# Retention and mixture-of-experts block: another order of VectorE's, TensorE's and GpSimd's work in the attention chunk

**Trace summary.** The page is one execution under the profiler, slowest core; times in us unless marked ns, Lnnn a source line. Parts: engine busy times, 40 slices in busy tenths (PEclk is TensorE's granted clock), DMA queues, the critical chain, the costliest instruction groups (busy, mean ns, idle before and its releaser), DMA issues.

```text
span 856.1 us, 16663 instructions
## 1 busy us (share of the span) xinstructions
PE 744.6 (87%) x5374; PEld 653.8 (76%) x5374; DVE 536.1 (63%) x1355; ACT 334.5 (39%) x674; POOL 548.1 (64%) x636
## 2 busy tenths in 40 slices
PE   4699699989999999998219999999999999999870
PEld 3588587878777778877218999999999999989760
DVE  6356477676677766777518566575757575663471
ACT  4244244344343434343304333343425243334392
POOL 4346466666776666765535676767677676767676
PEclk9899899999999999999559999999999999999995
DMA  8512523433222323221040425243342425323742
GB/s 234 189 32 55 138 61 46 62 51 61 61 55 50 49 61 61 55 49 41 25 150 10 136 45 147 44 134 58 64 134 46 132 43 141 50 44 50 232 196 75
DMA packets 55507, 72.10 MB, mean 84 GB/s; under 512 B 8095, under 2 KB 46751, under 8 KB 53281
## 3 DMA queue, kind: packets, MB, share of 16 engines
q1 hardware_dynamic: 41504, 53.60, 23.1%
q0 software_dynamic: 13952, 17.88, 11.8%
HBM read 49.24 MB, written 22.23 MB: 83 GB/s over the span
## 4 chain that ended last, share of the span: by engine, by line
PE 42%; POOL 17%; issue 14%; DVE 14%; DMA 6%; ACT 3%; SPq 3%; POOLq 1%; DVEq 0%; ACTq 0%
PE ps_h L1163 6%; PE ps_h L1164 6%; PE ps_h L1165 6%; PE ps_out L1163 6%; PE ps_out L1165 6%; PE ps_out L1164 6%; POOL srstd L908 6%; POOL slot_ids L898 3%; DMA xt_raw<-in_xT 2%; DVE normed L712 2%; DMA slot_ids<-token,slot 2%; PE ps_x L1173 2%; DVE zstat L738 1%; DVE z L735 1%; POOL qk L890 1%
## 5 line engine op out<-in xcount | busy, mean ns | idle before, releaser
L1117 ACT ACTIVATE hidden<-ps_h,b_all 128x512 f32<-128x512 f32 x128 | 88.1, 689 | 181.5 <-PE ps_h L1165 152.9
L1163 PE MATMUL ps_out<-w_hi,h_hi 128*128 128x256 f32 x512 | 144.5, 282 | 5.0 <-DVE h_lo L1249 5.0
L1164 PE MATMUL ps_out<-w_lo,h_hi 128*128 128x256 f32 x512 | 144.3, 282 | 0.0
L1165 PE MATMUL ps_out<-w_hi,h_lo 128*128 128x256 f32 x512 | 144.3, 282 | 0.0
L1397 POOL DMA_INDIRECT acc_rows<-rows_out,acc_at_u x56 | 94.1, 1681 | 47.4 <-POOL rows_out L1394 36.6
L1247 DVE CAST h_hi<-hidden 128x512 fp32r<-128x512 f32 x112 | 55.0, 491 | 104.2 <-ACT hidden L1117 103.7
L1249 DVE TENSOR_TENSOR h_lo<-hidden,h_hi 128x512 fp32r<-128x512 f32 x128 | 92.0, 719 | 25.8 <-ACT hidden L1117 21.9
L1163 PEld LDWEIGHTS ps_out<-w_hi,h_hi 128*128 128x128 f32 x512 | 97.2, 190 | 11.6 <-DVE h_lo L1249 6.2
L1163 PE MATMUL ps_h<-xg_hi,w_hi 128*128 128x512 f32 x256 | 104.3, 407 | 1.5 <-ACT hidden L1117 0.7
L1394 POOL TENSOR_SCALAR rows_out<-rows_out,share_u 128x256 f32<-128x256 f32 x56 | 85.6, 1529 | 27.7 <-DVE rows_out L1353 27.7
L1164 PE MATMUL ps_h<-xg_lo,w_hi 128*128 128x512 f32 x256 | 102.1, 399 | 0.0
(11 more groups left out here) (184 smaller groups left out, 1829.7 us busy)
## 6 DMA issues: line engine op xcount, KB each, us to landing
landing<-in_w1T SPq DMA_DIRECT2D x8, 1024.0 KB, 4.8
landing<-in_w SPq DMA_DIRECT2D x8, 1024.0 KB, 6.8
xt_raw<-in_xT SPq DMA_DIRECT2D x32, 128.0 KB, 5.3
x_tok<-in_xk SPq DMA_DIRECT2D x32, 128.0 KB, 5.3
x_again<-in_xT SPq DMA_DIRECT2D x32, 128.0 KB, 5.8
acc_rows<-x SPq DMA_DIRECT2D x32, 128.0 KB, 4.3
x_rows<-x SPq DMA_DIRECT2D x32, 128.0 KB, 4.8
acc_all<-acc_rows SPq DMA_DIRECT2D x8, 512.0 KB, 9.7
```

The source lines that it names most:

```text
L1117: act.activation(hidden[:, k % 2, :], ps_h[k % 2][:, :], ACT.Relu, bias=bias).then_inc(s["relu_done"], 1)
L1163: pe.matmul(out_, a_hi, b_hi, start=first, stop=False, skip_group_check=True)
L1164: pe.matmul(out_, a_hi, b_lo, start=False, stop=False, skip_group_check=True)
L1165: return pe.matmul(out_, a_lo, b_hi, start=False, stop=last, skip_group_check=True)
```

**Starting point.**

- time, median of 3 runs: 856.37 us (855.47 to 859.33)
- the profiled execution: 858.12 us, its span 856.1 us
- busy, TensorE matmul: 744.6 us (87%)
- busy, VectorE: 536.1 us (63%)
- busy, ScalarE: 334.5 us (39%)
- busy, GpSimd: 548.1 us (64%)
- chain that ended last: PE 42%, POOL 17%, issue 14%, DVE 14%, DMA 6%

**Computes.**

```python
def _layernorm(x, axis=-1, eps=1e-05):
    m = jnp.mean(x, axis=axis, keepdims=True)
    v = jnp.var(x, axis=axis, keepdims=True)
    return (x - m) / jnp.sqrt(v + eps)
...
            q, k, v = (qkv[..., :QK], qkv[..., QK:2 * QK], qkv[..., 2 * QK:])
            q, k = _xpos(q, k)
...
            retention = jnp.einsum('bhtd,bhsd->bhts', q, k) * scale * dm[None]
            out = jnp.einsum('bhts,bhsv->bhtv', retention, v)
...
            normed = ((x - mu) / jnp.sqrt(var + EPS)).reshape(Bsz, L, VD)
            gate = jax.nn.silu(hidden_states @ w_gated.T)
            y = gate * normed @ w_proj.T
...
        logits = xf @ gate_w.T
        scores = jax.nn.softmax(logits, axis=-1)
        topv, topi = jax.lax.top_k(scores, K)
        gates = topv / jnp.sum(topv, axis=-1, keepdims=True)
...
        h = jax.nn.relu(jnp.einsum('ecd,ehd->ech', de, fc1_w) + fc1_b)
        eo = jnp.einsum('ech,ehd->ecd', h, fc2_w) + fc2_b
        gathered = eo.reshape(E * cap, Dm)[flat_idx]
        out = jnp.sum(gathered * (gates * w)[:, :, None], axis=1)
...
    x = _layernorm(x + _L0_attn_ref(...), axis=-1)
    x = _layernorm(x + _L0_ffn_ref(...), axis=-1)
```

**Patch.** All edits are in the attention stage; no instruction is added to the arithmetic and none is taken away.

- VectorE: the routing of m2 (best two, index, choice, shift, spread) becomes that of m3 and moves from the end of the step to between the sums and the normalisation of m1; the slots of m3 become those of m4 and go with it. The new state and the probs of m0 now stand ahead of the row statistics of m2, and the state ahead of the probs.
- TensorE: the state product (ps_o, k_fade) moves ahead of the scores (ps_s).
- GpSimd: the root of the row statistics moves from before the decayed queries to after the scatter.
- ScalarE: the scaled rows x1 of m3 move from the start of the step to after the copy of the queries and keys.
- The stores of x1 in the queue of SyncE go from m2 to m3, and the second load of x waits for y of two chunks before.

```diff
--- before.py
+++ after.py
@@ -274,7 +274,7 @@
         ps_o = psum("ps_o", [P, 512])
         ps_y = psum("ps_y", [P, 512])
 
-        names = """const_in decay_in drow_out fades_in fade_set gw_in ids_set
+        names = """sp_held const_in decay_in drow_out fades_in fade_set gw_in ids_set
         centred drow_ready fixed small_set zero_set
         qk_done v_done g_done t_done s_done o_done u_done n_done y_done c_done gate_pe
         xhi_done v_out gate_done t_out square_done ghi_done gate_act
@@ -352,7 +352,7 @@
                 m = Chunk(b + 1, c)
                 if m.live and Chunk(b, c).live:
                     load_columns(m)
-                m = Chunk(b, c, 2)
+                m = Chunk(b, c, 3)
                 if m.live:
                     sp.wait_ge(s["x1_done"], m.n + 1)
                     sp.dma_start(acc_rows[bass.ds(m.n * P, P), :], x1[:, m.par, :]).then_inc(x1_saved[m.par], 16)
@@ -363,6 +363,7 @@
                 m = Chunk(b, c)
                 if m.live:
 
+                    hold(sp, s["y_done"], m.n - 1, s["sp_held"])
                     load_again(m)
                 if isinstance(b, int) and b == 1 and c == 0:
 
@@ -399,12 +400,6 @@
             act.wait_ge(s["small_set"], 3)
 
             def step(b, c):
-                m = Chunk(b, c, 3)
-                if m.live:
-                    act.wait_ge(s["zshift_done"], m.n + 1)
-                    need(act, x1_saved[m.par], m.uses() * 32)
-                    act.activation(x1[:, m.par, :], z[:, m.par, :], ACT.Identity, bias=zshift[:, m.par, :],
-                                   scale=zrstd[:, m.par, :]).then_inc(s["x1_done"], 1)
                 m = Chunk(b, c, 1)
                 if m.live:
                     act.wait_ge(s["o_done"], m.n + 1)
@@ -433,6 +428,12 @@
                         proj_out(0)
                     if isinstance(m.n, int) and m.n == 1:
                         proj_out(1)
+                m = Chunk(b, c, 3)
+                if m.live:
+                    act.wait_ge(s["zshift_done"], m.n + 1)
+                    need(act, x1_saved[m.par], m.uses() * 32)
+                    act.activation(x1[:, m.par, :], z[:, m.par, :], ACT.Identity, bias=zshift[:, m.par, :],
+                                   scale=zrstd[:, m.par, :]).then_inc(s["x1_done"], 1)
                 m = Chunk(b, c, 1)
                 if m.live:
                     act.wait_ge(s["n_done"], m.n + 1)
@@ -574,20 +575,10 @@
                             o = pe.matmul(ps_y[:, E * i:E * i + E], wp_rows[:, k, P * i:P * i + P], gw_mid[:, k, :],
                                           start=k == 0, stop=k == KD - 1)
                     o.then_inc(s["gate_pe"], 1)
-                if m0.live:
-                    pe.wait_ge(s["t_out"], m0.n + 1)
+                if m0.live and m0.c < NC - 1:
+
+                    pe.wait_ge(s["kfade_done"], m0.b * (NC - 1) + m0.c + 1)
                     pe.wait_ge(s["v_out"], m0.n + 1)
-                    pe.wait_ge(s["gate_done"], m0.n + 1)
-
-                    for g in range(2):
-                        for j in range(4):
-                            r = slice(DK * j, DK * j + DK)
-                            o = pe.matmul(ps_s[:, j, P * g:P * g + P], qk_t[r, m0.par, 2 + g, :], qk_t[r, m0.par, g, :],
-                                          start=True, stop=True)
-                    o.then_inc(s["s_done"], 1)
-                if m0.live and m0.c < NC - 1:
-
-                    pe.wait_ge(s["kfade_done"], m0.b * (NC - 1) + m0.c + 1)
                     if m1.live:
                         pe.wait_ge(s["normed_done"], m1.n + 1)
                     for g in range(2):
@@ -597,6 +588,17 @@
                                           k_fade[:, m0.par, DK * h:DK * h + DK],
                                           v_pad[:, m0.par, h, DV * (h % 2):DV * (h % 2) + DV], start=True, stop=True)
                     o.then_inc(s["u_done"], 1)
+                if m0.live:
+                    pe.wait_ge(s["t_out"], m0.n + 1)
+                    pe.wait_ge(s["v_out"], m0.n + 1)
+                    pe.wait_ge(s["gate_done"], m0.n + 1)
+
+                    for g in range(2):
+                        for j in range(4):
+                            r = slice(DK * j, DK * j + DK)
+                            o = pe.matmul(ps_s[:, j, P * g:P * g + P], qk_t[r, m0.par, 2 + g, :], qk_t[r, m0.par, g, :],
+                                          start=True, stop=True)
+                    o.then_inc(s["s_done"], 1)
                 if isinstance(m0.n, int) and m0.n == 0:
                     pe.wait_ge(s["gate_dve"], 1)
                     turn_proj(0)
@@ -806,7 +808,7 @@
                    .then_inc(s["slot_done"], 1)
 
             def step(b, c):
-                m0, m1, m2, m3 = (Chunk(b, c, lag) for lag in range(4))
+                m0, m1, m2, m3, m4 = (Chunk(b, c, lag) for lag in range(5))
                 if m2.live:
                     gt_low(m2)
                 if m0.live:
@@ -815,28 +817,36 @@
                     setup(m0.n)
                 if m1.live:
                     sums(m1)
+                if m3.live:
+                    best_two(m3)
+                    best_at(m3)
+                    chosen(m3)
+                if m4.live:
+                    slots(m4)
+                if m3.live:
+                    shift(m3)
+                    spread(m3)
+                if m1.live:
                     norm(m1)
                 if m3.live:
                     place_sums(m3)
+                if m0.live and m0.c < NC - 1:
+                    new_state(m0)
+                if m0.live:
+                    decayed(m0)
                 if m2.live:
                     stats(m2)
-                if m0.live:
-                    decayed(m0)
-                if m0.live and m0.c < NC - 1:
-                    new_state(m0)
-                if m2.live:
-                    best_two(m2)
-                    shift(m2)
-                    best_at(m2)
-                    spread(m2)
-                    chosen(m2)
-                if m3.live:
-                    slots(m3)
 
             def end():
 
-                a, b, c = (Chunk(B - 1, c) for c in range(1, NC))
+                first, a, b, c = (Chunk(B - 1, c) for c in range(NC))
+                best_two(a)
+                best_at(a)
+                chosen(a)
                 gt_low(b)
+                shift(a)
+                spread(a)
+                slots(first)
                 place_sums(a)
                 sums(c)
                 slots(a)
@@ -948,8 +958,6 @@
                     norm_root(m1)
                 if m0.live and m0.c < NC - 1:
                     decay_k(m0)
-                if m2.live:
-                    row_root(m2)
                 if m0.live and m0.c > 0:
                     decay_q(m0)
                 if m1.live and Chunk(b + 1, c, 1).live:
@@ -962,6 +970,8 @@
                     scatter_ids(Chunk(b, c, 4))
                 if m3.live:
                     next_token(m3)
+                if m2.live:
+                    row_root(m2)
                 if Chunk(b, c, -1).live:
                     rotated_sum(Chunk(b, c, -1))
```

More of the change, by code:

```diff
@@ L576, in step @@
                     o.then_inc(s["gate_pe"], 1)
+                if m0.live and m0.c < NC - 1:
+                    pe.wait_ge(s["kfade_done"], m0.b * (NC - 1) + m0.c + 1)
+                    pe.wait_ge(s["v_out"], m0.n + 1)
+                    if m1.live:
+                        pe.wait_ge(s["normed_done"], m1.n + 1)
+                    for g in range(2):
+                        for j in range(4):
+                            h = 4 * g + j
+                            o = pe.matmul(ps_o[DK * j:DK * j + DK, DV * g:DV * g + DV],
+                                          k_fade[:, m0.par, DK * h:DK * h + DK],
+                                          v_pad[:, m0.par, h, DV * (h % 2):DV * (h % 2) + DV], start=True, stop=True)
+                    o.then_inc(s["u_done"], 1)
                 if m0.live:
@@ L587, in step @@
                     o.then_inc(s["s_done"], 1)
-                if m0.live and m0.c < NC - 1:
-                    pe.wait_ge(s["kfade_done"], m0.b * (NC - 1) + m0.c + 1)
-                    if m1.live:
-                        pe.wait_ge(s["normed_done"], m1.n + 1)
-                    for g in range(2):
-                        for j in range(4):
[L595 to L599, removed]
                 if isinstance(m0.n, int) and m0.n == 0:
```

**Forecast.** It took a VectorE-GpSimd ring to set VectorE's schedule and, through probs and state, TensorE's. About 0.9 us over some 29 steady chunks is 26 us, expert stage unchanged: 856.4 - 26 gives 830 us, range 820 to 847.

**Outcome.** The kernel now needs 3.9% less time.

The kernel after takes 824.76 us (median of 4 runs, 822.76 to 828.55) against 857.85 us for the kernel before on the same chip: a ratio of 0.961, 95% interval 0.957 to 0.964. That is 33 us less. The profiled execution has a span of 822.0 us against 856.1.

A forecast was written before the change was run, and what follows sets the result against it.

The forecast's parts named there:

- two mutual waits of VectorE and GpSimd: Attention stage: VectorE waits 84.9 us for GpSimd's root, GpSimd 77.6 us for VectorE's row statistics; together they delay TensorE.
- the ring: VectorE and GpSimd waiting for each other in the attention stage; estimated at 10.6 to 10.9 us a chunk after the change.
- The tail fits into the wait: VectorE's routing tail, about 2.0 us, goes into its wait of about 2.8 us a chunk for GpSimd's root.
- The vanished wait for the row statistics: On GpSimd, the row root goes behind the scatters, so its 2.49 us wait for VectorE's row statistics vanishes.
- probs free of them: On VectorE, probs and state no longer stand behind z and its statistics, about 1.1 us.
- the gain per chunk: Attention stage: about 0.9 us over some 29 steady chunks, 26 us in all.
- the hole: TensorE stands still about 0.8 us a chunk, nearly all at the probs-times-values product behind the query-key projection.
- The way to a slower kernel: TensorE waits about 1.2 us a chunk for the root chain, giving about 862 us; chance of slower 0.08.

**Why the prediction was right, and where it was off.**

The prediction was 830 us with a range of 820 to 847, and faster; measured were 824.76 us.

**The bound.** It said that TensorE looks fullest but stands still ahead of the probs-times-values product, held by two mutual waits of VectorE and GpSimd. This was right. With 0.44 us of TensorE's work taken out of each chunk the old kernel did not get faster (854.36 us, ratio 1.000, chunk 11.70 us as before). After the change TensorE is busy for 47.00 of 47 us. The four products left out were those of x with the router's weights.

**The main cause.** A ring through GpSimd and VectorE held the chunk at 11.5 of its 11.70 us: the root of the heads, the normalisation, z and its statistics, the root of the row statistics, then on GpSimd the decayed queries, the scatters and the rotated sum, and the root of the heads again. With the routing tail alone moved, the chain ran through this ring in every chunk, and a chunk took 11.48 us; before, two of the four chunks of a sequence had run through the tail instead. The change opens the ring by putting the row root behind the scatters: with tail and row root moved GpSimd waited for the row statistics 0.8 us in all, where it had waited 77.7 with the tail alone, and the chunk fell to 11.14. It goes with two other moves, the tail ahead of the normalisation and the state product, new state and probs ahead. With the row root left in its old place and the other two moves made, the kernel took 886.42 us; with the routing tail left in its old place, 878.66 us; both slower than before the change, while all three give 824.76. The root can be late because the tail that uses it is a step later, and probs can go ahead of the statistics because nobody waits early for these any more. The row root and the order of the state were not run alone, so what each costs by itself is not shown.

**The tail fits into the wait.** The forecast put the 2.0 us of the routing tail into VectorE's wait of 2.8 us for the root of the heads. Right, but it was not a gain of 2 us by itself. Moved alone it cut VectorE's wait for the root from 84.9 to 26.6 us, and the steady chunk only from 11.70 to 11.48 us, as GpSimd went on waiting 77.7 us for the statistics. That kernel took 842.17 us against 856.10, and of these 14 us about 8 are a stall at the start that its profile did not have. The moved tail is a condition of the rest.

**The vanished wait for the row statistics, and probs free of them.** The forecast let GpSimd's wait for these statistics vanish and probs and state no longer stand behind them. Right: GpSimd's wait fell from 77.6 to 11.7 us. With the tail and the row root moved and probs left behind the statistics the chunk was 11.14 us; probs and state ahead brought it to 10.52.

**The size.** Here the sum was too small: 26 us forecast, 33 us measured. The term that was mis-sized is the gain per chunk. It was put at 0.9 us, from 11.7 now to 10.6 to 10.9 for the ring and 10.7 for TensorE; measured is 11.70 to 10.52, 1.17 us, and over the forecast's 29 steady chunks that would be 34 us. TensorE's lost time was read off its idle time, 0.8 us a chunk, nearly all of it ahead of the probs-times-values product. The size of that one place was right: by the starts of the matmuls, over 16 chunks, the hole there was 0.75 us on average and is gone. But it was not nearly all. Ahead of the transposes of the queries and keys, which wait for GpSimd's sum of the rotated parts, the step from start to start fell from 0.46 to 0.23 us, and ahead of the query-key projection from 0.50 to 0.39. Idle time does not show this in full: the record of a projection matmul is 0.40 us long while the next starts 0.23 us after it, so a hole of 1.08 us is listed as 0.91.

**The risk.** The way to a slower kernel was that the state product, now ahead of the scores, waits 1.2 us a chunk for the normalised rows. Its price of 862 us does not follow from its own terms: 1.2 less the hole of 0.8 us, over 29 chunks, is 12 us, which gives 868. It did not come: in the chunk of 250 us these are ready at 251.21 and the product starts at 251.76. But the margin is small. With the same 0.44 us of TensorE's work taken out of the new kernel, the chunk fell by 0.14 us only and the rest became waits.

**Left open.** A load of x behind the first expert weights stalls the second sequence by 8.1 us in the profile before and 9.1 after, and by -0.3 to 4.9 us in the profiles of the other kernels. It moved totals by as much as a part of the change did. It did not make the measured gain, since it is about the same in both profiles. The load took 16.3 us from issue to landing before and 17.6 after. Behind the wait TensorE's granted clock was 0.75 and 0.60 from 95 to 105 us, a mix of its two levels of 2.4 and 1.2 GHz; with the tail alone moved, where ScalarE waited 1.73 us for this load, it stayed at 1.00. What sets the length of the load was not tried.

**What to carry to other kernels.**

An engine that is 93% busy can still be waiting: take a little of its work out, and see whether the time moves. Where two engines wait for each other within one step, find the closed chain and move all that hangs on the late result, its users a step later included; here the kernel without the move of the row root was 3.5% slower than the old one, that without the move of the tail 2.5% slower, and all three moves together were 4% faster. Measure a hole by the starts of the instructions on both sides of it, not by busy time, and over many chunks: in one chunk it was 1.08 us, on average 0.75.

**What the runs showed of the hardware.**

The new order makes two instructions longer that it does not change. The product of the normalised rows with the gate on VectorE (gated), which reads two SBUF tiles, now runs beside GpSimd's decayed queries (q_fade) and beside the low part of x on GpSimd (xt_lo). Three chunks of the kernel after:

```profile
229.60 0.73 POOL L944 TENSOR_TENSOR q_fade<-qk_t,fade_q 128x256 f32<-128x256 f32 x1
229.78 1.09 DVE L721 TENSOR_TENSOR gated<-normed,gate 128x512 f32<-128x512 f32 x1
230.29 1.17 POOL L893 TENSOR_TENSOR xt_lo<-xt_raw,xt_hi 128x256 fp32r<-128x256 f32 x1
...
240.19 0.74 POOL L944 TENSOR_TENSOR q_fade<-qk_t,fade_q 128x256 f32<-128x256 f32 x1 [0.34 <-ACT qk_t L422]
240.61 0.86 DVE L721 TENSOR_TENSOR gated<-normed,gate 128x512 f32<-128x512 f32 x1
...
251.06 0.72 POOL L893 TENSOR_TENSOR xt_lo<-xt_raw,xt_hi 128x256 fp32r<-128x256 f32 x1
251.25 1.09 DVE L721 TENSOR_TENSOR gated<-normed,gate 128x512 f32<-128x512 f32 x1
```

The medians of gated and xt_lo over the stage went from 692 to 1080 ns and from 727 to 1171 ns. With the tail alone moved, where xt_lo ran beside instructions that read PSUM, it took 730 ns; with tail and row root moved both are as long as here. So it is the row root behind the scatters that brings them together.

Only the one that starts second grows. The one that starts first keeps the length it had before the change: q_fade 0.73 us, xt_lo 0.72 us at 251.06. The second grows by the time it overlaps the first, less about 0.14 us. At 229.78 gated starts 0.55 us before the end of q_fade and is 0.40 longer, at 240.61 it is 0.32 and 0.17, and at 230.29 xt_lo starts 0.58 before the end of gated and is 0.44 longer. Spans on GpSimd are rough, but these repeat to 0.02 us over the steady chunks. The Trainium skill says, in "SBUF — State Buffer" under "Who interferes with whom", that a VectorE instruction with two inputs in SBUF contends with a GpSimd instruction that reads SBUF, and that the order of issue decides which of the two blocks. The trace agrees with both. Whether the 0.4 us costs time here is not shown: VectorE and GpSimd are busy 37.6 and 37.7 of 47 us, but gated stands on the chain that is close behind TensorE.
